# Interleaved channel pairs in a feed-forward stage, and a score product padded to 128 rows

### What does this kernel compute?

```python
h = h + attn(layernorm(h))               # 16 heads of 16, softmax, causal
h = h + ffn(layernorm(h))

def ffn(x):                              # 256 -> 1024 -> 256
    u = bit_linear(x, w1)
    u = depthwise_conv1d(u, conv_w, conv_b)   # 3 taps along the tokens
    u = silu(u)
    return bit_linear(u, w2)

def bit_linear(x, w):
    scale = 127.0 / clip(max(abs(x), axis=-1), 1e-5)     # one per token
    xq = clip(round(x * scale), -128, 127) / scale
    ...                                  # w rounded to -1, 0, 1
    return xq @ wq.T
```

### What does the change do?

The hidden values, in f32 and rounded to f16, are laid out as pairs of chunks with the two chunks of a pair side by side: `(pair, token, 2)` in place of `(chunk, token)`. SiLU writes them at every second element, the maximum runs over two axes with the neighbours innermost, the scale is repeated over neighbours, and the contraction reads its f16 operand at every second element. Which engine does what stays. Apart from that, the second score product takes 128 rows in place of 32, of which 96 hold zeros that GpSimd writes at the start.

```diff
-        head_rows = sb("head_rows", [2 * H, H * L], BF16)
+        head_rows = sb("head_rows", [P, H * L], BF16)
-        neg_t = sb("neg_t", [2 * H, T], BF16)
+        neg_t = sb("neg_t", [P, T], BF16)
...
+        hid_pairs = [hid[:, r, :, :].rearrange("p c t -> p (c t)").rearrange("p (q t j) -> p q t j", t=T, j=2) for r in range(2)]
...
-                    mm = nc.tensor.matmul(o, hid_q[r][:, c, t * P:(t + 1) * P], w2t[:, c, :],
+                    mm = nc.tensor.matmul(o, hid_q[r][:, c // 2, t * P:(t + 1) * P, c % 2], w2t[:, c, :],
...
-                nc.scalar.activation(hid[:, r, 2 * q:2 * q + n, :].rearrange("p c t -> p (c t)"),
-                                     pre[:, k:k + n, :].rearrange("p c t -> p (c t)"), ACT.Silu).then_inc(s["silu_ready"], 1)
+                nc.scalar.activation(hid_pairs[r][:, q, :, 0:n].rearrange("p t j -> p j t"),
+                                     pre[:, k:k + n, :], ACT.Silu).then_inc(s["silu_ready"], 1)
...
+            nc.gpsimd.memset(head_rows[:, :], 0.0).then_inc(s["set_up"], 1)
+            nc.gpsimd.memset(neg_t[:, :], 0.0).then_inc(s["set_up"], 1)
...
-                v = hid[:, r, 2 * q:2 * q + 2, :]
-                nc.gpsimd.tensor_tensor(v, v, hscale[:, :].unsqueeze(1).broadcast_to([P, 2, T]),
+                v = hid_pairs[r][:, q, :, :]
+                nc.gpsimd.tensor_tensor(v, v, hscale[:, :].unsqueeze(2).broadcast_to([P, T, 2]),
...
-                V.tensor_reduce(top[:, :], hid[:, r, :, :].rearrange("p c t -> p t c"), AX_X, ALU.max,
+                V.tensor_reduce(top[:, :], hid_pairs[r].rearrange("p q t j -> p t q j"), AX_XY, ALU.max,
                                 apply_absolute_value=True).then_inc(s["top_ready"], 1)
...
-                V.tensor_scalar(hid_q[r][:, 2 * q:2 * q + 2, :], hid[:, r, 2 * q:2 * q + 2, :], ROUND, ROUND,
+                V.tensor_scalar(hid_q[r][:, q, :, :], hid_pairs[r][:, q, :, :], ROUND, ROUND,
```

More of the change, by code:

```diff
@@ L8 @@
 AX_X = mybir.AxisListType.X
+AX_XY = mybir.AxisListType.XY
 F32 = mybir.dt.float32
@@ L170, in build @@
         w2_raw = hid[:, 1, SC:HC, :].rearrange("p c t -> p (c t)")
-        hid_q = [y_norm[:, :, :, :].rearrange("p r t d -> p (r t d)").bitcast(F16).rearrange("p (c t) -> p c t", t=T),
-                 sb("hid_q", [P, HC, T], F16)[:, :, :]]
+        hid_pairs = [hid[:, r, :, :].rearrange("p c t -> p (c t)").rearrange("p (q t j) -> p q t j", t=T, j=2) for r in range(2)]
+        hid_q = [y_norm[:, :, :, :].rearrange("p r t d -> p (r t d)").bitcast(F16).rearrange("p (q t j) -> p q t j", t=T, j=2),
+                 sb("hid_q", [P, HC // 2, T, 2], F16)[:, :, :, :]]
         o_copy = sb("o_copy", [P, TT, D], F32)
@@ L376, in _ @@
             pe.wait_ge(s["wabs"], 2)
-            pe.wait_ge(s["set_up"], 1)
+            pe.wait_ge(s["set_up"], 7)
             nc.tensor.matmul(bank[7][:, 0:2], ones[:, :], wsum[:, :], start=True, stop=True).then_inc(s["wsum_psum"], 1)
@@ L457, in contract_last @@
                             mm = nc.tensor.matmul(bank[t][:, 0:D],
-                                                  hid_q[(B - 1) % 2][:, c, t * P:(t + 1) * P], w2t[:, c, :],
+                                                  hid_q[(B - 1) % 2][:, c // 2, t * P:(t + 1) * P, c % 2], w2t[:, c, :],
                                                   start=(c == 0), stop=(c == HC - 1))
@@ L542, in _ @@
             nc.scalar.activation(tab_rows[3 * L:P, :], r1[3 * L:P, :], ACT.Copy).then_inc(s["low_ready"], 1)
-            nc.scalar.activation(head_rows[:, :], r2[0:2 * H, :], ACT.Copy).then_inc(s["low_ready"], 1)
+            act.wait_ge(s["set_up"], 7)
+            nc.scalar.activation(head_rows[0:2 * H, :], r2[0:2 * H, :], ACT.Copy).then_inc(s["low_ready"], 1)
             act.wait_ge(s["xhat_tp"], 1)
@@ L560, in put_max @@
                 act.wait_ge(s["neg_psum"], b + 1)
-                nc.scalar.activation(neg_t[:, :], bank[2][0:2 * H, 0:T // 2].bitcast(BF16),
+                nc.scalar.activation(neg_t[0:2 * H, :], bank[2][0:2 * H, 0:T // 2].bitcast(BF16),
                                      ACT.Copy).then_inc(s["neg_ready"], 1)
@@ L681, in silu @@
                 n = min(2, VC - 2 * q)
-                nc.scalar.activation(hid[:, r, 2 * q:2 * q + n, :].rearrange("p c t -> p (c t)"),
-                                     pre[:, k:k + n, :].rearrange("p c t -> p (c t)"), ACT.Silu).then_inc(s["silu_ready"], 1)
+                nc.scalar.activation(hid_pairs[r][:, q, :, 0:n].rearrange("p t j -> p j t"),
+                                     pre[:, k:k + n, :], ACT.Silu).then_inc(s["silu_ready"], 1)
                 if n == 1:
                     act.wait_ge(s["conv_psum"], b + 1)
-                    nc.scalar.activation(hid[:, r, VC, :], bank[VC % 4][:, :], ACT.Silu,
+                    nc.scalar.activation(hid_pairs[r][:, q, :, 1], bank[VC % 4][:, :], ACT.Silu,
                                          bias=cb[:, VC:HC]).then_inc(s["silu_ready"], 1)
@@ L780, in _ @@
             nc.gpsimd.memset(emb_tab[:, :], 0.0).then_inc(s["set_up"], 1)
-            pool.wait_ge(s["set_up"], 5)
+            nc.gpsimd.memset(head_rows[:, :], 0.0).then_inc(s["set_up"], 1)
+            nc.gpsimd.memset(neg_t[:, :], 0.0).then_inc(s["set_up"], 1)
+            pool.wait_ge(s["set_up"], 7)
             pool.wait_ge(s["emb_stat"], 3)
@@ L939, in _ @@
             V.tensor_tensor_scan(y_row, y_low, y_high, 0.0, ALU.max, ALU.min).then_inc(s["lev_chain"], 1)
-            dve.wait_ge(s["set_up"], 5)
+            dve.wait_ge(s["set_up"], 7)
             dve.wait_ge(s["lev_chain"], 5)
@@ L1139, in scale_last @@
                 dve.wait_ge(s["hs_ready"], B)
-                v = hid[:, (B - 1) % 2, 2 * q:2 * q + 2, :]
-                V.tensor_tensor(v, v, hscale[:, :].unsqueeze(1).broadcast_to([P, 2, T]),
+                v = hid_pairs[(B - 1) % 2][:, q, :, :]
+                V.tensor_tensor(v, v, hscale[:, :].unsqueeze(2).broadcast_to([P, T, 2]),
                                 ALU.mult).then_inc(s["last_scaled"], 1)
```

### Where does the old version spend its time?

One profiled execution on the slowest core, in us unless ns is written; L12 is line 12 of the kernel. 1 busy time (PEld: TensorE's weight loads), 2 busy tenths in 40 slices (PEclk: granted clock), 3 DMA queues, 4 the chain that ended last, 5 costly groups with the idle time before them and its releaser, 6 DMA issues.

```text
span 371.3 us, 4364 instructions
## 1 busy us (share of the span) xinstructions
PE 271.7 (73%) x1301; PEld 168.2 (45%) x1301; DVE 315.7 (85%) x460; ACT 187.4 (50%) x304; POOL 210.0 (57%) x143
## 2 busy tenths in 40 slices
PE   2655899696978869979939569596695668856355
PEld 1510477374655647566515135253352335424343
DVE  5668748978888887876697999999999999999794
ACT  3406134364645455848966725767366574754010
POOL 2005052366759595844446949494974848869190
PEclk9999999698989898996976969899898998989586
DMA  7300000002031120302020002010100101010103
GB/s 262 126 0 1 2 0 0 0 3 57 1 58 28 29 56 1 58 0 57 0 57 2 1 1 55 0 58 1 56 2 0 56 0 56 0 46 10 57 2 113
DMA packets 22208, 12.19 MB, mean 33 GB/s; under 512 B 17216, under 2 KB 21568, under 8 KB 21936
## 3 DMA queue, kind: packets, MB, share of 16 engines
q1 hardware_dynamic: 22192, 11.99, 11.7%
HBM read 3.60 MB, written 4.19 MB: 21 GB/s over the span
## 4 chain that ended last, share of the span: by engine, by line
DVE 53%; PE 24%; issue 14%; ACT 5%; DMA 1%; DVEq 1%; SPq 1%; ACTq 0%
DVE top L1115 12%; DVE pre L1108 7%; PE bank L340 6%; DVE pre L1101 6%; DVE count L981 5%; DVE hid_q L1154 5%; PE bank L317 4%; PE bank L327 3%; DVE y_norm L1154 3%; PE bank L282 2%; DVE onehot L984 2%; DVE stats L1022 2%; DVE onehot L978 1%; PE bank L408 1%; ACT xr L593 1%
## 5 line engine op out<-in xcount | busy, mean ns | idle before, releaser
L850 POOL TENSOR_TENSOR hid<-hid,hscale 128x1024 f32<-128x1024 f32 x30 | 77.0, 2587 | 14.0 <-ACT hscale L693 14.0
L408 PE MATMUL bank<-xs_t,w1t 128*128 128x512 f16 (+1 forms) x256 | 68.8, 418 | 3.7 <-DVE pre L1108 2.6
L791 POOL TENSOR_TENSOR hid<-hid,count 128x1024 f32<-128x1024 f32 x16 | 42.3, 2654 | 40.3 <-ACT hid L567 40.3
L1115 DVE TENSOR_REDUCE top<-hid 128x512 f32<-128x4096 f32 x8 | 57.7, 7214 | 0.3 <-ACT hid L686 0.3
L682 ACT ACTIVATE hid<-pre 128x1024 f32<-128x1024 f32 (+1 forms) x32 | 30.7, 959 | 40.5 <-DVE pre L1108 27.8
L843 POOL TENSOR_TENSOR pre<-pre,side 128x511 f32<-128x511 f32 x16 | 22.7, 1418 | 42.1 <-DVE pre L1108 42.1
L408 PEld LDWEIGHTS bank<-xs_t,w1t 128*128 128x128 f16 x256 | 26.0, 105 | 36.2 <-issue 10.3
L653 ACT ACTIVATE pre<-bank,cb,cws 128x512 f32<-128x512 f32 x56 | 41.8, 776 | 1.1 <-PE bank L408 0.3
L1108 DVE SCALAR_TENSOR_TENSOR pre<-bank,cws,pre 128x511 f32<-128x511 f32 x56 | 39.6, 743 | 0.6
L317 PE MATMUL bank<-v_blk,hid 128*128 128x68 f32 x256 | 35.7, 299 | 3.1 <-DVE y_norm L1009 3.1
L317 PEld LDWEIGHTS bank<-v_blk,hid 128*128 128x128 f32 x256 | 34.7, 215 | 5.5 <-DVE y_norm L1009 3.6
(11 more groups left out here) (131 smaller groups left out, 537.1 us busy)
## 6 DMA issues: line engine op xcount, KB each, us to landing
out<-h SPq DMA_DIRECT2D x7, 512.0 KB, 2.8
hid<-in_w SPq DMA_DIRECT2D x2, 1024.0 KB, 8.0
wa<-in_w_attn SPq DMA_DIRECT2D x1, 768.0 KB, 5.0
out<-h SPq DMA_DIRECT2D x2, 256.0 KB, 2.1
wp<-in_w_proj SPq DMA_DIRECT2D x1, 256.0 KB, 9.2
emb<-in_emb SPq DMA_DIRECT2D x1, 128.0 KB, 2.1
r<-in_ck SPq DMA_DIRECT2D x2, 64.0 KB, 2.0
xs_t<-x_parts SPq DMA_TRANSPOSE x8, 4.3
```

What stands on the lines that cost most here:

```text
L408: mm = nc.tensor.matmul(bank[c % 4][:, :], w1t[:, j, c * P:(c + 1) * P], x_block(b, a * DC + j), start=(j == 0 and a == 0), stop=(j == DC ...
L791: nc.gpsimd.tensor_tensor(e, e, count[:, r:r + 1, :].broadcast_to([P, 2, T]), ALU.mult).then_inc(s["weighted"], 1)
L850: nc.gpsimd.tensor_tensor(v, v, hscale[:, :].unsqueeze(1).broadcast_to([P, 2, T]), ALU.mult).then_inc(s["scaled"], 1)
L1115: V.tensor_reduce(top[:, :], hid[:, r, :, :].rearrange("p c t -> p t c"), AX_X, ALU.max, apply_absolute_value=True).then_inc(s["top_ready" ...
```

### How long did it take before?

| what | value |
|---|---|
| time, median of 3 runs | 372.44 us (372.08 to 372.78) |
| the profiled execution | 373.08 us, its span 371.3 us |
| busy, of the span | DVE 315.7 (85%), PE 271.7 (73%), POOL 210.0 (57%), ACT 187.4 (50%) |
| chain that ended last, by engine | DVE 53%, PE 24%, issue 14%, ACT 5% |
| the chain's costliest line | DVE top L1115, 12% |
| mean granted TensorE clock | 0.894 of full speed |

### What was expected?

VectorE was taken to bound the feed-forward stage, busy 22.86 of 23 us. Seven maxima, each 2.4 to 2.9 us shorter, save 17 to 20 us, less about 1 us for strided accesses: 354 us, range 347 to 364.

### Faster or slower?

Change in run time: -3.9%.

The changed kernel takes 357.38 us (median of 4 runs, 356.94 to 359.86) where the kernel before takes 372.31 us. The ratio is 0.961, 95% interval 0.957 to 0.966. In the profiled execution (356.94 us, span 355.1 us) VectorE is busy for 295.7 us in place of 315.7, TensorE for 264.5 in place of 271.7 and ScalarE for 188.9 in place of 187.4.

A forecast was written before the change was run, and what follows sets the result against it.

The forecast's parts named there:

- The maximum's new length: VectorE's maximum over eight chunks, 7.21 us: at the contiguous rate it takes about 4.3 to 4.8 us, 2.4 to 2.9 less.
- What seven shorter maxima are worth: Feed-forward stage: seven maxima on a saturated VectorE or in the tail, 2.4 to 2.9 us less each, save 17 to 20 us.
- Where the loss was looked for: SiLU writes and contraction weight loads at every second element: only 0.4 us free per period, about 1 us taken off in all.
- The padded product: Second score product at 128 rows: streams the same 512 columns in 439 ns, costs the same, counted as nothing.
- The rival: GpSimd's multiplication, scale repeated innermost, takes 3.9 us for 2.59; about 378 us if the maximum gains little; slower given 0.08.

### Why was the prediction right, and which of its terms were not?

Forecast were 354 us (347 to 364) by a shorter maximum on a saturated VectorE. Measured were 357.4 us, 0.961 of before (0.957 to 0.966). The main cause is the one forecast: with two neighbours side by side the maximum over 4096 elements takes 4.42 us in place of 7.21 us, 1.08 ns an element. It is the place of the data: with the old layout and the same two-axis instruction it still took 7.24 us and the kernel 372.9 us. The layout alone gave 361.4 us, the padding alone 368.3 us.

**The maximum's new length.** Said: about 4.3 to 4.8 us. Measured: 4.42 us. The Trainium skill, "SBUF — State Buffer", in the remark on cachelines in the section "Door 1: The DMA port swizzle", says that two accesses in a row to one 16-byte line are enough for full bandwidth. This trace agrees: two neighbouring f32 values, then a jump, and the rate is 1.08 ns an element, near the 1.18 ns (fixed cost included) of the contiguous maximum over 1024 in the same kernel.

**What seven shorter maxima are worth.** Said: 17 to 20 us, since VectorE stays the limit, less about 1 us for the slower SiLU and weight reads. This term was mis-sized. The layout alone brought 11.1 us; in the traces the seven periods between the first and the last maximum fell by 10.4 us where the maxima fell by 19.6. The step that failed is that VectorE stays busy throughout. Its busy time in these periods fell by 18.9 us, but its idle time grew from 3.8 to 12.3 us, and these 8.5 us are nearly all of the missing 9.2.

Most of that is TensorE's clock: with thrown-away products filling TensorE's idle time in front of the contraction, the seven periods took 138.6 us in place of 144.7, VectorE's idle time was 4.8 us, and the kernel took 350.2 us, 7.1 less. The 6.1 us between the two traces is rough, since two traces of the same feed-forward work took 144.7 and 147.0 us. In the changed kernel TensorE stands idle for 3.1 us while VectorE rounds; after that the granted clock goes from 1.00 to 0.50 (2.4 to 1.2 GHz), the first half of the contraction takes 3.31 us in place of 1.91, and a tap, the convolution, the last SiLU and the next maximum come later by it. In the kernel before, the half-clock stretch stood behind the idle time under the long maximum, on transposes and one expansion, while VectorE had work of its own. The gap in front of the contraction was 3.2 us there as well, and the contraction ran in 1.92 us. The shorter maximum moved the half-clock stretch onto the path.

TensorE's gap in front of the contraction is made by a second wait. VectorE's pair of roundings takes 1.28 us when GpSimd is idle, and 3.2 to 3.4 us when it stands among GpSimd's multiplications. With the pair moved to where GpSimd is idle it takes 1.28 us, the contraction follows without idle time, and the changed kernel takes 342.1 us; the same move in the kernel before brought nothing (371.8 us against 372.3). As work of VectorE's own the roundings cost the changed kernel nothing more: 27.7 us over the seven periods, against 28.0 before. With the thrown-away products they took 29.7 us, since all six pairs were held up where three had been before, while single roundings got shorter; these 1.7 us and 1.0 us of idle time are most of the 3.1 us that stay missing there. The Trainium skill, "SBUF — State Buffer", section "Who interferes with whom", says that GpSimd and VectorE's two-port modes share one pair of ports, held for a whole instruction. The trace agrees: a multiplication of 4 elements takes 2.12 us and ends within 0.04 us of GpSimd's running addition, and takes 0.22 us where GpSimd is idle.

**Where the loss was looked for.** Said: strided SiLU writes and strided weight reads, with only 0.4 us free. The place was right, since that chain (contraction, convolution, SiLU, maximum) did become the one that the maximum waits for, 0.5 us a period; a tap behind the same contraction cost VectorE another 0.8 us. The cause was not. The SiLU grew by 0.09 us for two chunks, and the contraction with strided weights takes 1.92 us at full clock, the same as with contiguous ones.

**The padded product.** Said: streams the same 512 columns in 439 ns and should cost the same. This was wrong. Alone it took the kernel from 372.6 to 368.3 us (0.988, 0.986 to 0.991). The duration stayed (443 ns), but products alternating between 128 and 32 rows started 0.32 us apart, and with 128 rows on both 0.22 us, since there the weights of the next product load beside the running one, and next to a product of 32 rows they wait; 64 rows brought nothing (372.4 us). Other pairs of row counts weren't run. The kernel before had the sign of it: 9.7 us of idle time in front of 32 weight loads of the small product, put down to "issue". The Trainium skill, "TensorE: Matmul & The Clock Gate", section "Part 3: Packing small matmuls — row/col tiling", says in its list of what overlaps that weight loads overlap running matmuls only when their row groups differ. Here it is the other way round: loads of the full 128 rows overlap a running 128-row product, and loads of 32 or 64 rows wait for it. The measurement decides. The same section also lets a load into the background weight buffer run ahead of running matmuls; the loads of 128 rows fit that, but it doesn't say why those of 32 or 64 rows wait.

**GpSimd.** The rival was a multiplication half as slow again by its repeated scale. It went the other way: median 2377 ns before, 2170 ns after. What makes it faster wasn't tried.

The layout alone, at 361.4 us, would have lain in the range too. That the whole came as near to 354 us as 357.4 is in part luck: the layout brought 7.5 us less than the forecast's own sum gives with the measured maximum (7 x 2.80, less 1), and the padding, for which it had counted nothing, gave 4.3 us back.

### What carries over to other kernels?

Lay out what a reduction reads so that two neighbours are contiguous: that was enough for 1.08 ns an element, about the rate of a contiguous read, and the writers (SiLU 9% longer) and readers (none) paid little. When one engine's longest instruction shrinks, look at what its waits become: here VectorE's idle time took back 8.5 of 19.6 us, most of it behind a half-clock stretch of TensorE, and moving two roundings and filling one gap brought 357.4 to 338.5 us. Read the spacing of back-to-back products and the idle time in front of weight loads, not the duration of one product.

### What did the runs show of the hardware that was not expected?

- Weights of 32 or 64 rows don't load beside a running 128-row product, nor weights of 128 rows beside a product of 32 or 64: starts 0.32 us apart, against 0.22 us with 128 rows on both, and 4.3 us in the kernel (32 rows against 128).
- Idle gaps of about the same length did not end alike: after 3.14 us without work the contraction ran at half clock, 3.31 us for 16 products, and after 3.20 us in the kernel before at full clock, 1.92 us.
- GpSimd's multiplication of 1024 elements by a scale takes 2170 ns when the scale repeats innermost and 2377 ns when it repeats outermost.
- A VectorE operation of 4 elements a partition took 2.12 us beside a running addition of GpSimd, and 0.22 us where GpSimd was idle.
